# Graph network, 64 graphs: the head stage's first group prepared inside the graph-convolution stage, its logits behind the last projection

## The diff under test

Stage E's layer norm has buffers and semaphores of its own. Group 0's whole preparation, and group 1's layer norm, are put between the iterations of stage D's sweep; group 2's layer norm goes into ticks -1 to 3 of stage E. The row DMAs of group 0 are issued ahead of the two loads of stage E's adjacency. The logits of units 0 and 1 stand right behind the last projection in TensorE's stream, and the ticks begin at -3, not at -9. `keep_V` of group 0 waits for half of stage D, that of group 1 for all of it.

```diff
-TICKS = range(-HEADS - 1, UNITS + HEADS)
+TICKS = range(VALUES_FROM - HEADS, UNITS + HEADS)
+def once(stage, group=0):
+    def only(g, b, _):
+        if g == group:
+            stage(g)
+    return only
 SyncE
-            sp.wait_ge(d_T, NG)
+            sp.wait_ge(e_c, 2)
+            place_rows(0)
+            sp.wait_ge(d_T, NG)
             for g in range(2):
                 load_adj3(g)
-            sp.wait_ge(e_c, 2)
             for g in range(NG + 2):
-                if g < NG:
+                if 0 < g < NG:
                     place_rows(g)
 GpSimd
-... (1, [(-4, add_b2), (2, ln_pow(D_PH))]), (3 / NG, [(2, ln_pow(E_PH))]))
+... (1, [(-4, add_b2), (2, ln_pow(D_PH)), (-7, once(pow_e)), (-15, once(lambda g: pow_e(1)))]))
+                if t == 0:
+                    pow_e(2)
 VectorE
-                        (1, ln_shift(D_PH, True))]),
-                  (3 / NG, [(2, ln_stats(E_PH, lambda g, b: dve.wait_ge(d_x3, g + 1))), (1, ln_shift(E_PH))]))
+                        (1, ln_shift(D_PH, True)), (-6, once(stats_e)), (-8, once(shift_e)), (-10, once(low_hT)), (-12, once(low_kq)),
+                        (-14, once(lambda g: stats_e(1))), (-16, once(lambda g: shift_e(1)))]))
+                if t == -1:
+                    stats_e(2)
+                if t == 1:
+                    shift_e(2)
 ScalarE
-                  (3 / NG, [(0, lambda g, b, _: apply_e(g, range(GW)))]))
+                       (-8, once(lambda g: apply_e(0, range(GW)))), (-9, once(high_hT)), (-11, once(high_kq)),
+                       (-18, once(lambda g: apply_e(1, range(GW))))]))
-                if g == 0 and c == 0:
-                    act.wait_ge(d_x3, NG)
+                if g < 2 and c == 0:
+                    act.wait_ge(d_x3, NG // 2 * (g + 1))
+                if t in (2, 3):
+                    apply_e(2, ((0, 1), (2, 3))[t - 2])
 TensorE
-                  (1, [(1, d_trans), (-1, d_agg), (-2, d_project)]))
+                  (1, [(1, d_trans), (-1, d_agg), (-2, d_project), (-9, once(first_he)), (-11, once(keys_and_queries))]))
-            pe.wait_ge(c_x2, NG)
-            transpose_he(0)
-            pe.wait_ge(d_t, NG)
+            for u in range(2):
+                pe.wait_ge(d_t, NG - 1 + u)
+                logits(u)
             pe.wait_ge(d_HTk, NG)
             pe.wait_ge(d_adjT, NG)
...
-                if 0 <= t < UNITS:
+                if 2 <= t < UNITS:
                     logits(t)
```

More of the change, by code:

```diff
@@ L27 @@
 ROW_K = 2 * GW
-TICKS = range(-HEADS - 1, UNITS + HEADS)
-A_PH, B_PH, D_PH, E_PH = range(4)
+TICKS = range(VALUES_FROM - HEADS, UNITS + HEADS)
+A_PH, B_PH, D_PH = range(3)
+def once(stage, group=0):
[3 more added lines that the diff above has]
+    return only
 def by_pairs(stage):
@@ L106, in build @@
         nmr = sb("nmr", [P, 2, GW])
+        bn_e = sb("bn_e", [P, 2, GW, 6])
+        mv_e = sb("mv_e", [P, 2, GW, 2])
+        ve_e = sb("ve_e", [P, 2, GW])
+        rstd_e = sb("rstd_e", [P, 2, GW])
+        nmr_e = sb("nmr_e", [P, 2, GW])
         work = [sb(f"work{i}", [P, 2, GW, P]) for i in range(7)]
@@ L152, in build @@
         ln_rstd, ln_nmr, ln_h = sem("ln_rstd"), sem("ln_nmr"), sem("ln_h")
+        le_bn, le_mv, le_ve = sem("le_bn"), sem("le_mv"), sem("le_ve")
+        le_rstd, le_nmr, le_h = sem("le_rstd"), sem("le_nmr"), sem("le_h")
         x_ld = [sem(f"x_landed{i}") for i in range(2)]
@@ L381, in add_b2, with pow_e @@
                 pool.tensor_tensor(t, t, bcast(b2row[:, :]), ALU.add).then_inc(d_t1, 1)
-            sweep((STEPS, [(0, h_minus_n)]), (1, [(-4, add_b2), (2, ln_pow(D_PH))]), (3 / NG, [(2, ln_pow(E_PH))]))
+            def pow_e(g):
+                b = g % 2
+                pool.wait_ge(le_ve, g + 1)
+                back(pool, le_h, g - 1)
+                pool.tensor_tensor(rstd_e[:, b], ve_e[:, b], half[:, :], ALU.pow).then_inc(le_rstd, 1)
+            sweep((STEPS, [(0, h_minus_n)]), (1, [(-4, add_b2), (2, ln_pow(D_PH)), (-7, once(pow_e)), (-15, once(lambda g: pow_e(1)))]))
             pool.wait_ge(d_HT, NG)
@@ L403, in mask_values @@
                 pool.tensor_scalar(M_s[:, b], adj_s[:, b], -1.0, -NEG, ALU.add, ALU.mult).then_inc(e_M, 1)
-            ln_pow_e = ln_pow(E_PH)
             for t in TICKS:
@@ L412, in _ @@
                     normalize(t - 3)
+                if t == 0:
+                    pow_e(2)
                 if h == 2 and 0 <= g < NG - 3:
-                    ln_pow_e(g + 3, (g + 3) % 2, 0)
+                    pow_e(g + 3)
                 if h == 6 and 0 <= g + 1 < NG:
@@ L628, in relu_add, with stats_e, shift_e, low_hT @@
                                          ALU.max, ALU.add).then_inc(d_x3, 1)
+            def stats_e(g):
+                b = g % 2
+                dve.wait_ge(d_x3, g + 1)
+                for j in range(GW):
+                    last = dve.bn_stats(bn_e[:, b, j], x_all[:, g, j])
+                last.then_inc(le_bn, 1)
+                dve.wait_ge(le_bn, g + 1)
+                back(dve, le_nmr, g - 1)
+                for j in range(GW):
+                    last = dve.bn_aggr(mv_e[:, b, j], bn_e[:, b, j])
+                last.then_inc(le_mv, 1)
+                dve.wait_ge(le_mv, g + 1)
+                back(dve, le_rstd, g - 1)
+                dve.tensor_scalar(ve_e[:, b], mv_e[:, b, :, 1], EPS, None, ALU.add).then_inc(le_ve, 1)
+            def shift_e(g):
+                b = g % 2
+                dve.wait_ge(le_rstd, g + 1)
+                back(dve, le_h, g - 1)
+                dve.scalar_tensor_tensor(nmr_e[:, b], mv_e[:, b, :, 0], -1.0, rstd_e[:, b], ALU.mult,
+                                         ALU.mult).then_inc(le_nmr, 1)
+            def low_hT(g):
+                b = g % 2
+                dve.wait_ge(e_hi, g + 1)
+                dve.tensor_tensor(split[:, b, 1], ps[:, 5 - b], split[:, b, 0].bitcast(F32), ALU.subtract).then_inc(e_lo, 1)
+            def low_kq(g):
+                b = g % 2
+                dve.wait_ge(e_kqhi, g + 1)
+                dve.scalar_tensor_tensor(kq_lo[b], ps[0:KQ, 5 - b], ckq[0:KQ, 0:1], kq_hi[b].bitcast(F32), ALU.add,
+                                         ALU.subtract).then_inc(e_kqlo, 1)
             def constant_rows(g, b, _):
@@ L681, in to_x4 @@
                                          ALU.mult, ALU.add).then_inc(e_x4, 1)
[L683 to L697, removed]
             for t in TICKS:
@@ L709, in _ @@
                     low_kq(g + 1)
+                if t == -1:
+                    stats_e(2)
+                if t == 1:
+                    shift_e(2)
                 if h == 1 and 0 <= g < NG - 3:
-                    stats_e(g + 3, (g + 3) % 2, 0)
+                    stats_e(g + 3)
                 if h == 4 and 0 <= g < NG - 3:
-                    shift_e(g + 3, (g + 3) % 2, 0)
+                    shift_e(g + 3)
                 if h == 5 and 0 <= g - 1 < NG:
@@ L864, in apply_e, with high_hT, high_kq @@
             def apply_e(g, graphs):
-                t, b = g + NG * E_PH, g % 2
+                b = g % 2
                 if graphs[0] == 0:
-                    act.wait_ge(ln_nmr, t + 1)
+                    act.wait_ge(le_nmr, g + 1)
                     back(act, e_o, g - 3)
                 for j in graphs:
-                    last = act.activation(he_ring[g % 4][:, j], x_all[:, g, j], ACT.Relu, bias=nmr[:, b, j:j + 1],
-                                          scale=rstd[:, b, j:j + 1])
+                    last = act.activation(he_ring[g % 4][:, j], x_all[:, g, j], ACT.Relu, bias=nmr_e[:, b, j:j + 1],
+                                          scale=rstd_e[:, b, j:j + 1])
                 if graphs[-1] == GW - 1:
-                    last.then_inc(ln_h, 1)
+                    last.then_inc(le_h, 1)
+            def high_hT(g):
+                b = g % 2
+                act.wait_ge(e_T, g + 1)
+                back(act, e_Vk, (g - 1) * HEADS)
+                if g < 2:
+                    act.wait_ge(e_c, 2)
+                act.activation(split[:, b, 0], ps[:, 5 - b], ACT.Copy).then_inc(e_hi, 1)
+            def high_kq(g):
+                b = g % 2
+                act.wait_ge(e_kq, g + 1)
+                if g >= 2:
+                    act.wait_ge(e_rows[b], g // 2 * 160)
+                act.activation(kq_hi[b], ps[0:KQ, 5 - b], ACT.Identity, bias=ckq[0:KQ, 0:1]).then_inc(e_kqhi, 1)
             sweep((STEPS, [(1, high_h), (-2, keep_nat), (0, reset), (-3, keep_g), (1, high_g), (0, candidate_and_update)]),
-                  (1, [(-2, keep_HT), (0, ln_apply(D_PH, hd_s, lambda t: back(act, d_HT, t - NG * D_PH - 1), True)), (-3, scale_o)]),
-                  (3 / NG, [(0, lambda g, b, _: apply_e(g, range(GW)))]))
+                  (1, [(-2, keep_HT), (0, ln_apply(D_PH, hd_s, lambda t: back(act, d_HT, t - NG * D_PH - 1), True)), (-3, scale_o),
+                       (-8, once(lambda g: apply_e(0, range(GW)))), (-9, once(high_hT)), (-11, once(high_kq)),
+                       (-18, once(lambda g: apply_e(1, range(GW))))]))
```

(19 more changed lines are left out.)

## The computation

```python
h = jnp.maximum(_layernorm(x, axis=-1), 0.0)
x = x + _L2_gnn_ref(h, adj, L2_gnn_W, L2_gnn_b)      # graph convolution, stage D below
h = jnp.maximum(_layernorm(x, axis=-1), 0.0)
x = x + _L3_gnn_ref(h, adj, ...)                     # eight heads, stage E below

def _L2_gnn_ref(X, adj, W, b):
    adj_hat = adj + jnp.eye(N, dtype=adj.dtype)
    d = jnp.sum(adj_hat, axis=-1) ** (-0.5)
    adj_norm = d[..., :, None] * adj_hat * d[..., None, :]
    H = jnp.matmul(adj_norm, X)
    return jax.nn.relu(jnp.einsum('bnf,of->bno', H, W) + b)

def _L3_gnn_ref(feats, adj_mat, fc_w, fc_b, q_w, q_b, k_w, k_b, fp_w, fp_b):
    feat_proj = (feats @ fc_w + fc_b).reshape(bs, n, HEADS, dim).transpose(0, 2, 1, 3)
    q = feat_proj @ q_w + q_b
    k = feat_proj @ k_w + k_b
    logits = q + jnp.swapaxes(k, -1, -2)
    masked = logits + (1.0 - adj_mat[:, None]) * NEG
    attn = jax.nn.softmax(jax.nn.leaky_relu(masked, negative_slope=0.01), axis=-1)
    out = (attn @ feat_proj).transpose(0, 2, 1, 3).reshape(bs, n, HEADS * dim)
    return jax.nn.sigmoid(out @ fp_w + fp_b + feats)
```

## Baseline

| | |
|---|---|
| time, median of 3 (lowest to highest) | 999.74 us (999.17 to 1000.22) |
| the profiled execution: time, span | 999.65 us, 997.8 us |
| TensorE busy | 904.1 us (91%) |
| ScalarE busy | 782.5 us (78%) |
| VectorE busy | 749.1 us (75%) |
| GpSimd busy | 654.1 us (66%) |
| chain that ended last | PE 46%, POOL 24%, ACT 10%, DVE 9%, issue 9% |

### One profiled run, no edit

How to read it: one execution, slowest core, us unless ns; L and a number is a source line. 1 busy time by engine, 2 the same in 40 slices (tenths; PEclk the granted TensorE clock), 3 DMA queues, 4 the chain that set the end, 5 groups by cost and what they waited for, 6 DMA issues and landing times.

```text
span 997.8 us, 18638 instructions
## 1 busy us (share of the span) xinstructions
PE 904.1 (91%) x5433; PEld 768.0 (77%) x5433; DVE 749.1 (75%) x2717; ACT 782.5 (78%) x1581; POOL 654.1 (66%) x560
## 2 busy tenths in 40 slices
PE   4777689999999999999999878499999999999997
PEld 3667568888888888888888677377777788777896
DVE  4798866666666666666689999488888788888885
ACT  3799787777777777777766579499989898898996
POOL 2477535655555656565666657388878888888896
PEclk9999999999999999999999979799999999999999
DMA  7240000000000000000000022000000100000000
GB/s 201 69 131 25 1 1 1 1 1 1 1 1 1 2 1 1 1 1 1 1 1 22 22 68 82 14 14 25 26 26 25 46 26 25 25 25 26 26 25 22
DMA packets 48139, 25.36 MB, mean 25 GB/s; under 512 B 2852, under 2 KB 47607, under 8 KB 48039
## 3 DMA queue, kind: packets, MB, share of 16 engines
q1 hardware_dynamic: 46768, 23.44, 8.3%
q10 hardware_dynamic: 1078, 0.53, 0.2%
q0 software_dynamic: 192, 0.20, 0.1%
HBM read 18.92 MB, written 4.19 MB: 23 GB/s over the span
## 4 chain that ended last, share of the span: by engine, by line
PE 46%; POOL 24%; ACT 10%; DVE 9%; issue 9%; SPq 1%; DMA 1%; POOLq 0%; DVEq 0%; ACTq 0%
POOL edges L396 11%; PE ps L1047 11%; PE ps L1049 11%; PE ps L1048 11%; POOL gT_all L389 6%; PE ps L1100 6%; POOL edges L389 5%; ACT work L733 3%; PE ps L1079 3%; DVE bn L426 2%; ACT hT_all L860 1%; ACT work L779 1%; POOL work L403 1%; DMA hT_all<-in_L_gnn_fc_w 1%; PE ps L1169 1%
## 5 line engine op out<-in xcount | busy, mean ns | idle before, releaser
L371 POOL TENSOR_TENSOR work<-hT_all,work 128x512 f32<-128x512 f32 x80 | 120.6, 1508 | 181.4 <-ACT work L825 181.4
L1047 PE MATMUL ps<-split,gru_w 128*128 128x512 f32 x480 | 197.4, 411 | 1.4 <-DVE split L574 1.4
L1049 PE MATMUL ps<-split,gru_w 128*128 128x512 f32 x480 | 190.1, 396 | 0.0
L1048 PE MATMUL ps<-split,gru_w 128*128 128x512 f32 x480 | 190.0, 396 | 0.0
L1169 PE MATMUL ps<-hT_all,edges 128*128 128x128 f32 x1024 | 141.1, 281 | 11.4 <-ACT edges L895 11.3
L1169 PEld LDWEIGHTS ps<-hT_all,edges 128*128 128x128 f32 x1024 | 125.4, 191 | 22.7 <-ACT edges L895 20.2
L396 POOL TENSOR_TENSOR edges<-edges,small 128x512 f32<-128x512 f32 x128 | 134.4, 1050 | 10.8 <-DVE small L654 10.8
L375 POOL TENSOR_TENSOR work<-work 128x512 f32<-128x512 f32 x80 | 129.1, 1614 | 6.3
L597 DVE SCALAR_TENSOR_TENSOR work<-ps,gate_b,work 128x512 f32<-128x512 f32 x80 | 60.0, 751 | 78.7 <-ACT work L817 78.5
L349 POOL TENSOR_TENSOR rstd<-ve,half 128x4 f32<-128x4 f32 x64 | 66.4, 1038 | 78.7 <-DVE ve L436 59.9
L649 DVE TENSOR_REDUCE small<-edges 128x4 f32<-128x512 f32 x128 | 86.8, 678 | 41.3 <-ACT edges L889 41.0
(11 more groups left out here) (166 smaller groups left out, 2275.5 us busy)
## 6 DMA issues: line engine op xcount, KB each, us to landing
gT_all<-in_adj SPq DMA_DIRECT2D x32, 256.0 KB, 2.9
x_all<-in_x SPq DMA_DIRECT2D x16, 256.0 KB, 3.3
work<-in_adj SPq DMA_DIRECT2D x16, 256.0 KB, 2.8
out_x<-x_all SPq DMA_DIRECT2D x16, 256.0 KB, 2.6
gru_w<-split SPq DMA_DIRECT2D x64, 4.0 KB
gru_w<-gru_w SPq DMA_DIRECT2D x64, 4.0 KB
hT_all<-in_L_gnn_fp_w ACTq DMA_DIRECT2D x1, 512.0 KB, 8.2
hT_all<-in_L_gnn_fc_w SPq DMA_DIRECT2D x1, 512.0 KB, 8.3
```

What stands on the lines that cost most here:

```text
L371: pool.tensor_tensor(flat(diff[:, b]), hT_all[:, g], flat(cand_n[:, b]), ALU.subtract).then_inc(c_d, 1)
L1047: pe.matmul(ps[:, bank], hi, split[:, b, src], start=start, stop=False)
L1048: pe.matmul(ps[:, bank], lo, split[:, b, src], start=False, stop=False)
L1049: return pe.matmul(ps[:, bank], hi, split[:, b, src + 1], start=False, stop=stop)
```

## Forecast, written ahead of the run

A chain of latencies between convolution and heads, no engine's load, was the bound; 11.8 us earlier start less 0.5 stretch and 1.0 filling gave 10.3, so 999.7 - 10.3 = 989.4 us, range 986 to 993.5 us.

## Measured

| | before | after |
|---|---|---|
| time, median of 6 (lowest to highest) | 999.55 us (998.89 to 1000.22) | 985.10 us (982.47 to 987.23) |
| the profiled execution: time, span | 999.65 us, 997.8 us | 987.23 us, 985.4 us |
| TensorE busy | 904.1 us | 897.1 us |

What follows compares the result with a forecast made beforehand.

Steps and rivals of the forecast that it cites:

- The hidden chain: Between convolution and heads: group 0's product, splits and ten DMAs leave VectorE's 9.50 us gap; first unit 11.8 us earlier.
- the statistics of group 2: Just ahead of the first head unit on VectorE: they now hold it after the convolution, estimated at 1.5 us.
- the sum: Start of the heads: convolution end 633.86 plus 1.5 gives first unit at 635.4 us, 11.8 us earlier.
- The stretching of stage D: Graph convolution: work inserted while ScalarE and VectorE are nearly full stretches it, allowed at 0.5 us.
- nearly a wash: Convolution: three layer norms (1.94 us each on ScalarE) leave its tail, two with two copies come in, almost balancing.
- the way to the other side: Convolution: insertions and a late adjacency load delay every later iteration; about 1002 us; slower by over 0.2% had chance 0.02.
- The filling of the head stage: Head pipeline's start: group 2's norm now falls into it, allowed at 1 us.
- The steady part: Head stage after filling: same work at the same pace, so the gain stays to the end.
- The early logits: Start of the heads: the first two units' logits wait only for their banks; no separate size given.
- the closing step: Whole kernel: the 10.3 us gain is taken off 999.7 us, giving 989.4 us.

## Afterwards

### Why the forecast of 10.3 us fell short of the measured 14.45 us

The forecast, argued in the stretch between the graph convolution (stage D) and the heads (stage E), was that the new kernel would start the first unit of the heads some 10 us earlier and change nothing else: 989.4 us, with a range of 986 to 993.5 us. It took 985.10 us. The measured gain has two causes of like size. One was forecast: group 0's preparation no longer stands between the stages, which gave 9.1 us in the traces. One wasn't looked at: the new buffers moved the tile `split`, and the untouched GRU stage became 6.8 us shorter.

**The hidden chain: right, and 9.1 us of net gain in the traces.** Before the change VectorE ended stage D at 633.86 us and started the first unit at 647.22 us, since the unit's logits waited for a product, two splits and ten DMAs issued one behind another. The change runs them under stage D. That gap of 13.36 us became 1.35 us, the statistics of group 2 that now stand in it, for which 1.5 us had been allowed. This is what the change saves: 12.0 us, where the sum had 11.8. Of these, 2.5 us go to stage D and 0.4 us to the head stage. In a pair of kernels with the logits back in their ticks, one of them with the key and query product, its two splits and the ten DMAs put back behind stage D, that one took 993.12 us instead of 985.38 us, and its stretch from the last GRU sigmoid to the first unit was 82.5 instead of 74.0 us. So at least 8.5 of the 9.5 us won there are this chain's, and not those of the layer norms that left the tail.

**The stretching of stage D: mis-sized, 0.5 us forecast, 2.5 us measured.** From the last GRU sigmoid to the end of stage D on VectorE it was 70.2 us before (633.86 - 563.7) and 72.7 us after (633.08 - 560.4). The claim was that the moved work is nearly a wash, as three layer norms leave the tail. It isn't: with the inserted work the stage falls 6.0 us behind, and its lighter tail gives only 3.5 us of that back. This is VectorE's last step for the 11th of the 16 groups, before the change and after it:

```profile
620.92 0.68 DVE L627 SCALAR_TENSOR_TENSOR x_all<-hT_all,x_all 128x512 f32<-128x512 f32 x1
623.64 0.68 DVE L649 SCALAR_TENSOR_TENSOR x_all<-hT_all,x_all 128x512 f32<-128x512 f32 x1
```

Counted from the last sigmoid it ends at 57.9 us before (621.60 - 563.7) and at 63.9 us after (624.32 - 560.4), 6.0 us later; the last five groups bring this down to 2.5 us. The chain that ended last in the changed kernel goes through the inserted work:

```profile
593.25 0.79 DVE bn_e L657 x4
594.07 0.39 DVE mv_e L662 x4
...
602.26 0.86 ACT work L918 x2
...
606.15 0.48 ACT split L930
```

These are group 0's statistics, a part of its activations, and its split copy. The pieces shown are 2.52 us long together; that this is close to the 2.5 us is chance, since the stage had lost 6.0 us in between. So what the forecast named as the way to the other side, that each insertion delays the later iterations, did happen, and more than half of it was won back.

**The filling of the head stage: 1.0 us forecast, 0.4 us measured.** From the first unit to the end it was 350.6 us before and 351.0 us after. The steady part was forecast to keep its pace, and it did.

**The early logits: named as part of the mechanism, worth nothing at the start of the heads.** With them back in their ticks the kernel took 985.38 us, and the first unit started after the same 74.0 us, since VectorE was the later of the two. That the two logits wait only for their banks was true and had no price there. The head stage behind it was 1.2 us longer (352.2 against 351.0 us), at a granted clock of 0.73 in a stretch of 10 us where the changed kernel had 1.00. The forecast had no such term, and whether the place of the logits brings it about stays open.

**The step that failed.** It is the closing step, 10.3 us taken off 999.7 us, which counts only the stretch that the diff edits and takes it for granted that the stages ahead keep their time. The GRU stage, none of whose instructions changed, went from 424.4 to 417.6 us. The five new buffers shifted the tile `split`, which TensorE reads in every GRU matmul, from byte 209,568 to 209,920 of the partition, and these matmuls came closer together, with TensorE never idle: 6.8 us over 79 iterations of 18 matmuls are 4.8 ns for each. Their mean duration fell by 4 to 6 ns (one line's from 396 to 390 ns), and that of the matmuls that read other tiles stayed at 274 and 272 ns. Two opposite runs show it. With the new buffers allocated last, so that the old tiles stayed put, the changed kernel's GRU stage took 424.4 us and the kernel 993.96 us. With the unused buffers alone added to the old kernel, the stage took 417.7 us and the kernel 993.38 us, beside 1001.06 us for the old kernel on that chip: 7.7 us without any other change. With only `split`, and the small tile behind it, moved by 352 bytes in the old kernel, the stage took 416.8 us; that is one execution.

**The two together.** In the traces 9.1 us for the hand-over and the head stage (9.5 - 0.4) and 6.8 us for the place of the tile make 15.9 us. The profiled execution of the changed kernel shows 12.4 us, because it reached the first sigmoid 3.5 us later than the old kernel's. The edit doesn't explain that: four kernels with the changed instructions reached it between 138.4 and 142.9 us, and six with the old ones between 138.5 and 142.6 us. The six executions of the changed kernel lie between 982.47 and 987.23 us, which such a spread could account for, though the start was seen only in the profiled ones. The medians give the same picture with a wider margin. On one chip the changed kernel without the shift was 7.1 us faster than the old kernel (6.1 to 10.2), and the old kernel with the shift alone 7.7 us (6.4 to 10.5). Together this is 14.8 us, beside the measured 14.45. So the forecast part taken alone came to 7.1 us by the medians and 9.1 us in the traces, and not to the forecast 10.3.

**What stays open.** Why the place of `split` counts isn't shown. With `split` moved by 32 bytes, to a multiple of 64, the GRU stage took 422.8 us, and 423.3 us with the `work` tiles moved too; moved by 352 it took 416.8 and 417.7, and by 416 it took 417.3 us. So neither a multiple of 64 bytes nor one of 1024 explains it. Smaller steps between 32 and 352 bytes weren't tried.

### What to carry to other kernels

A new buffer is a change to every tile allocated behind it. Put new buffers last, or time the old kernel with the same buffers unused, before a gain is ascribed to the edit. Compare the stages that the diff doesn't touch first: one line for each, with its first and last start, splits a span into parts that must add up. Work moved out of a serial hand-over into a stage where two engines are both nearly full (ScalarE 20.00 and VectorE 18.51 of 20 us before the change) isn't free: here it cost 2.5 of 12.0 us at the end of the stage, and 6.0 us on the way.

### What the runs showed of the hardware

**The pace of back-to-back matmuls depends on where the moving operand lies.** These are consecutive 512-column matmuls of the GRU stage at a granted clock of 1.00 (2.4 GHz), in the timeline. Before the change:

```profile
303.44 0.40 PE L1049 MATMUL ps<-split,gru_w 128*128 128x512 f32 x1
303.68 0.40 PE L1047 MATMUL ps<-split,gru_w 128*128 128x512 f32 x1
303.92 0.39 PE L1048 MATMUL ps<-split,gru_w 128*128 128x512 f32 x1
304.15 0.40 PE L1049 MATMUL ps<-split,gru_w 128*128 128x512 f32 x1
304.38 0.40 PE L1047 MATMUL ps<-split,gru_w 128*128 128x512 f32 x1
```

And in the kernel before with `split`, and the small tile behind it that no matmul reads, moved by 352 bytes:

```profile
301.14 0.39 PE L1049 MATMUL ps<-split,gru_w 128*128 128x512 f32 x1
301.36 0.39 PE L1050 MATMUL ps<-split,gru_w 128*128 128x512 f32 x1
301.59 0.39 PE L1048 MATMUL ps<-split,gru_w 128*128 128x512 f32 x1
301.82 0.39 PE L1049 MATMUL ps<-split,gru_w 128*128 128x512 f32 x1
302.04 0.39 PE L1050 MATMUL ps<-split,gru_w 128*128 128x512 f32 x1
```

From start to start it is 0.235 us (304.38 - 303.44, over 4) against 0.225 us (302.04 - 301.14, over 4), with the same instructions. The difference of these rows is larger than that of the whole stage: over all such neighbours between 180 and 540 us the median is 234 ns before, 228 ns in the changed kernel and 227 ns in this last one.

The Trainium skill, on the page "TensorE: Matmul & The Clock Gate", section "Back-to-back issue gap", gives an isolated gap of N / 2.4 + 2.5 ns at 2.4 GHz; worked out for 512 columns, that is an estimate of 215.8 ns. Both stretches of rows above lie over it, by about 19 and 9 ns, and the measurement decides: in this kernel the gap isn't one number.

**The start of a program varies by some microseconds.** The profiled kernels reached the first sigmoid between 138.4 and 142.9 us. The windows view from 30 to 40 us shows one difference between the profiled executions of the changed kernel and the old one. Before:

```profile
30.00:40.00 10.00, 6.20 (x39) 5.71 (x40) 8.46 (x50) 7.02 (x20) 4.06 (x4) 0.83 0.26 75
```

After:

```profile
30.00:40.00 10.00, 6.87 (x33) 6.30 (x32) 7.50 (x47) 3.58 (x10) 2.85 (x3) 0.51 0.05 12
```

The granted clock, the third value from the end of each line, was 0.83 before and 0.51 after, so TensorE was at its lower level of 1.2 GHz for nearly all of the stretch, after 10 us at 1.00 in which it was busy all the time. The lower clock isn't what a late start needs, though. With all three tiles moved by 416 bytes the old kernel had 0.83 in this stretch, like the kernel before, and still reached the first sigmoid at 142.6 us. What sets the start wasn't found.

**Ten tiny DMAs cost their issues, one by one.** In the kernel with group 0's rows behind stage D, the first of ten DMAs, eight of 4 KB and two of 16 KB, was issued at 630.54 us, and the last one landed at 639.07 us (637.32 + 1.75). These are 8.5 us for 64 KB, of which 1.75 us are the last DMA's; the rest is issue after issue of 0.63 to 0.78 us and the short gaps between them. The Trainium skill, on the page "DMA: Bandwidth & Descriptors", section "Anatomy of one DMA — SWDGE (gpsimd) path", puts a fixed cost of about 2.0 us, whatever the size, on each DMA that GpSimd issues. These DMAs are issued by SyncE, and the 1.75 us measured for the last one is below that figure but close to it.
